# Routed experts: gathers ahead of the additions and casts on another engine; cross attention: a separate order for the opening

## The edit

In pass c, the casts of both row numbers go from GpSimd to VectorE; GpSimd's gather for a block is put out before, not after, the addition of an earlier block in the same step; GpSimd's register load for the addition's wait stands ahead of its other waits. ScalarE scales the rows for two blocks on ahead of the cast of the hidden rows. TensorE transposes the hidden rows after the first quarter of the next block's up product instead of ahead of it, and loads the register for the earlier expert later. In the last batch of the shared part, the low halves of the hidden rows are made on VectorE, GpSimd puts out that batch's table records without a break, and the first three gathers go out ahead of the last batch's addition to the output.

In pass a, the opening body gets a plan of its own: all four tiles of x and of the context are loaded at once into separate buffers, the biases are loaded by four DMAs of ScalarE's queue, the moments, the weight splits and the projections have other step numbers and banks, the bias strips and the mask are made in one go behind the moments, and the mask rows are stored within the first head group's turn. The diff is cut: hunks that only pass on `kind` or rename an index are left out.

```diff
...
@@ -118,6 +118,8 @@
         mask_words = o_un[:, 0:P].bitcast(I32)
         mask8 = o_un[:, 0:P].bitcast(U8)
         mask_stage = o_hi[:, 0, :]
+        x_spare = [sums[:, i, :] for i in range(2)]
+        c_spare = [a[:].rearrange("p g n -> p (g n)").bitcast(F32)[:, S:] for a in (o_hi, o_lo)]
         far_stage, far_hi, far_lo = den[0:NT * H, :], o_lo[0:NT * H, 0, :], o_lo[0:NT * H, 1, :]
 
         w_loaded = [sem(f"w_loaded{i}") for i in range(2)]
...
@@ -162,15 +166,29 @@
                 ((K, 0), run(32), 0), ((M, 2), [32], 2), ((V, 0), run(36), 1), ((Q, 1), run(40), 0), ((SP, 1), [40], 2),
                 ((K, 1), run(44), 1), ((V, 1), run(48), 0), ((M, 3), [48], 2), ((Q, 2), run(52), 1), ((SP, 2), [56], 2),
                 ((K, 2), run(56), 0), ((V, 2), [60, 60, 61, 61], 1)]
-        pieces = {j: at for j, at, _ in plan}
-        bank_of = {j: job_bank[i] for j, _, i in plan}
-        place = {j: i for j, _, i in plan}
+        first_plan = [((XT, 0), [4], 0), ((XT, 1), [5], 1), ((XT, 2), [6], 2), ((XT, 3), [7], 3), ((Q, 0), run(8), 4),
+                      ((CT, 0), [12], 5), ((CT, 1), [13], 0), ((CT, 2), [14], 1), ((CT, 3), [15], 2), ((K, 0), run(18), 3),
+                      ((V, 0), run(24), 1), ((Q, 1), run(28), 0), ((K, 1), run(32), 2), ((V, 1), run(36), 1), ((Q, 2), run(40), 0),
+                      ((K, 2), run(44), 2), ((V, 2), [50, 52, 54, 56], 1)]
+        places = job_bank + st_bank + [out_bank]
+        plans = {kind: {j: (at, i) for j, at, i in (first_plan if kind == "first" else plan)}
+                 for kind in ("first", "zero", "steady", "last", "end")}
+
+        def pieces(kind, j):
+            return plans[kind][j][0]
+
+        def place(kind, j):
+            return plans[kind][j][1]
+
+        def bank_of(kind, j):
+            return places[place(kind, j)]
+
         names = [j for j, _, _ in plan]
         ahead = [j for j in names if j[0] in (CT, XT) or j[0] in (Q, K) and j[1] < G3 or j[0] == V and j[1] < 3]
         late = [j for j in names if j[0] == O or j == (SP, G3)]
         present = {"first": ahead, "zero": [j for j in names if j not in late], "steady": names,
                    "last": [j for j in names if j not in ahead], "end": late}
-        done_order = {kind: sorted(js, key=lambda j: (pieces[j][-1], names.index(j))) for kind, js in present.items()}
+        done_order = {kind: sorted(js, key=lambda j: (pieces(kind, j)[-1], names.index(j))) for kind, js in present.items()}
         split_kinds = (CT, XT, Q, K)
         on_act = (V, M)
         ROUNDS = B - 2
...
@@ -222,8 +240,18 @@
             body("end", B, B % 2)
 
         STEPS = UNITS
-        MOMENTS = ((4, 7), (6, 9), (15, 18), (17, 20))
-        SPLITS = (10, 16, 23, 25)
+        MOMENTS = ((4, 5, 7), (6, 7, 9), (15, 16, 18), (17, 18, 20))
+        FIRST_MOMENTS = ((0, 0, 1), (1, 1, 2), (2, 2, 3), (3, 3, 4))
+        SPLITS, LOW_SPLITS = (3, 16, 22, 34), (4, 18, 24, 36)
+
+        def moments_at(kind):
+            return {"first": FIRST_MOMENTS, "zero": MOMENTS, "steady": MOMENTS, "last": (), "end": ()}[kind]
+
+        def x_tile(kind, t):
+            return x_spare[t - 2] if kind == "first" and t >= 2 else xn[:, t % 2, :]
+
+        def c_tile(kind, t):
+            return c_spare[t - 2] if kind == "first" and t >= 2 else cn[:, t % 2, :]
 
         block = ctx.enter_context(nc.Block())
 
@@ -261,17 +289,17 @@
 
             def body(kind, b, u):
                 more, own, late_too = kind in ("first", "zero", "steady"), kind in ("zero", "steady", "last"), kind in ("steady", "last", "end")
-                if more:
+                if kind in ("zero", "steady"):
                     for t in range(2):
-                        if kind != "first":
-                            sp.wait_ge(job_done, before(kind, b))
+                        sp.wait_ge(job_done, before(kind, b))
                         load(x, xn, x_loaded, b, t)
                         load(ctxt, cn, c_loaded, b, t)
                 if kind == "first":
-                    for n, w in enumerate((bq, bk, bv, bo)):
-                        for row in (0, DH):
-                            sp.dma_start(bstage[row:row + 1, n, :], w.rearrange("(a n) -> a n", a=1)).then_inc(b_loaded, 16)
+                    for t in range(NT):
+                        sp.dma_start(x_tile(kind, t), x[0, t * P:(t + 1) * P, :]).then_inc(x_first[t - 2] if t >= 2 else x_loaded[t], 16)
                     weights(0)
+                    for t in range(NT):
+                        sp.dma_start(c_tile(kind, t), ctxt[0, t * P:(t + 1) * P, :]).then_inc(c_first[t - 2] if t >= 2 else c_loaded[t], 16)
                     weights(1)
                     sp.dma_start(gate[:, 0:1], g_gate.rearrange("(a n) -> a n", a=1).broadcast_to([P, 1])).then_inc(const_loaded, 16)
                     for i in range(B):
@@ -296,24 +324,20 @@
                         keep(kind, b, b, G3, part)
                     for part in range(2):
                         stack(b, G3, part)
-                if more:
+                if kind in ("zero", "steady"):
                     for m, t in ((XT, 0), (XT, 1), (CT, 0)):
                         sp.wait_ge(job_done, upto(kind, b, (m, t)))
                         load(*((x, xn, x_loaded) if m == XT else (ctxt, cn, c_loaded)), b, t + 2)
                 if late_too:
                     store(0)
-                if more:
+                if kind in ("zero", "steady"):
                     sp.wait_ge(job_done, upto(kind, b, (CT, 1)))
                     load(ctxt, cn, c_loaded, b, 3)
                 if kind == "first":
-                    weights(2)
-                    weights(3)
-                    sp.wait_ge(mask_set, 1)
-                    sp.dma_start(mask_rows, mask_stage).then_inc(mask_stored, 16)
                     sp.dma_start(q_stack[MASK:MASK + 1, :, :], side_rows[0:1].unsqueeze(1).broadcast_to([1, H, S])).then_inc(sides_stored, 16)
                     sp.dma_start(k_stack[LOW:, :, :], side_rows[1:].unsqueeze(1).broadcast_to([P - LOW, H, S])).then_inc(sides_stored, 16)
                     sp.dma_start(q_stack[SIDE + 2 * NT:, :, :], side_rows[SIDE + 2 * NT - MASK:].unsqueeze(1).broadcast_to([P - SIDE - 2 * NT, H, S])).then_inc(sides_stored, 16)
-                    sp.wait_ge(mask_stored, 16)
+                    weights(2)
                 if late_too:
                     sums_of(2)
                     store(1)
@@ -323,7 +347,16 @@
                 for g in range(G3 if more else 0):
                     for part in range(2):
                         keep(kind, b, b + 1, g, part)
+                        if kind == "first" and g == 0:
+                            for i in range(2):
+                                sp.sem_inc((x_loaded, c_loaded)[part][i], 16)
+                            if part:
+                                sp.wait_ge(mask_stored, 16)
                         stack(b + 1, g, part)
+                        if kind == "first" and g == 0 and part == 0:
+                            sp.wait_ge(mask_set, 1)
+                            sp.dma_start(mask_rows, mask_stage).then_inc(mask_stored, 16)
+                            weights(3)
                     if kind == "first" and g == 0:
                         sp.dma_start(band[:], bands).then_inc(band_loaded, 16)
                     if kind == "first" and g == 1:
...
@@ -372,12 +405,16 @@
                         else:
                             pool.wait_ge(pooled, b * (NG * (GS - HG)) + adds(n - HG))
                             nc.gpsimd.tensor_tensor(acc[:, hh, :], acc[:, hh, :], mine, ALU.add).then_inc(pooled, 1)
-                    if kind in ("first", "zero", "steady"):
-                        for t, (_, at) in enumerate(MOMENTS):
-                            if step == at - 2:
-                                deviation(b, t)
-                    if kind == "first" and step in (MOMENTS[1][1], MOMENTS[2][1], MOMENTS[3][1], 3 * GS):
-                        strips_of((MOMENTS[1][1], MOMENTS[2][1], MOMENTS[3][1], 3 * GS).index(step))
+                    for t, (_, at, _) in enumerate(moments_at(kind)):
+                        if step == at:
+                            deviation(b, t)
+                    if kind == "first" and step == FIRST_MOMENTS[-1][1]:
+                        for g in range(2):
+                            load_strips(g)
+                        pool.wait_ge(const_loaded, 16 * (1 + B))
+                        nc.gpsimd.tensor_scalar(mask_stage, mask8, MASKED, None, ALU.mult).then_inc(mask_set, 1)
+                        for g in range(NG):
+                            strips_of(g)
                     g, off = divmod(step, GS)
                     g = (g - 1) % NG
                     if (SP, g) in present[kind]:
@@ -406,10 +443,6 @@
                     load_strips(g + 2)
 
             nc.gpsimd.memset(power[:], -0.5).then_inc(power_set, 1)
-            for g in range(2):
-                load_strips(g)
```

(127 more changed lines are left out.)

38 lines of the change are left out of this document (18 added, 20 removed).

## The program it belongs to

```python
# cross attention, 16 heads of 32
q = (layernorm(x) @ Wq + bq); k = ctx @ Wk + bk; v = ctx @ Wv + bv
attn = softmax(q @ k.T / sqrt(32) + rel_bias[clip(i - j)], masked by key)
x = x + tanh(g_xattn) * ((attn @ v) @ Wo + bo)
# feed forward block: z = self-attention result (kept in z_all), then
xn = rmsnorm(z) * w_ln2
shared = (silu(xn @ sWg) * (xn @ sWu)) @ sWd
p, i = top_k(softmax(xn @ Wgate + expert_bias), 2); p = p / p.sum()
routed = sum over the 2 chosen e of p_e * ((silu(xn @ Wg[e]) * (xn @ Wu[e])) @ Wd[e])
out = x + tanh(g_ffn) * (z + shared + routed)
```

## Where the time went without the edit

| what | before |
|---|---|
| median of 3 runs | 2498.39 us (2496.61 to 2503.72) |
| the profiled execution's own time | 2492.11 us |
| its span | 2490.3 us |
| PE (TensorE matmul) busy | 2193.2 us, 88% |
| DVE (VectorE) busy | 1506.9 us, 61% |
| ACT (ScalarE) busy | 1201.2 us, 48% |
| POOL (GpSimd) busy | 1401.2 us, 56% |
| addition to the output, POOL L1812 | 72 times, 1598 ns each, 144.1 us idle ahead of it |
| scaling of gathered rows, ACT L1927 | 72 times, 721 ns each, 192.9 us idle ahead of it |

### One profiled run, no edit

One profiled execution on the slowest core, in us unless ns is written; L12 is line 12 of the kernel. 1 busy time (PEld: TensorE's weight loads), 2 busy tenths in 40 slices (PEclk: granted clock), 3 DMA queues, 4 the chain that ended last, 5 costly groups with the idle time before them and its releaser, 6 DMA issues. The chain is left out here.

```text
span 2490.3 us, 50414 instructions
## 1 busy us (share of the span) xinstructions
PE 2193.2 (88%) x12864; PEld 977.9 (39%) x12865; DVE 1506.9 (61%) x4072; ACT 1201.2 (48%) x2316; POOL 1401.2 (56%) x1598
## 2 busy tenths in 40 slices
PE   3699999999999963899999999999948887898887
PEld 1233333333333211444444444444424443444443
DVE  4588888887888733656655566565526783333332
ACT  3255555555555433354544545455445653444443
POOL 3177767677676751365654655546534664555554
PEclk9899999999999986999999999999978898999999
DMA  4413223232232204452533524334234764555554
GB/s 155 151 48 111 90 87 109 72 107 96 86 116 71 71 26 130 140 147 86 151 118 111 147 90 146 116 118 130 80 107 86 165 148 91 97 93 93 94 92 79
DMA packets 221402, 264.60 MB, mean 106 GB/s; under 512 B 37400, under 2 KB 163468, under 8 KB 220852
## 3 DMA queue, kind: packets, MB, share of 16 engines
q1 hardware_dynamic: 197628, 212.81, 28.2%
q0 software_dynamic: 22976, 48.38, 11.3%
q10 hardware_dynamic: 520, 0.27, 0.0%
HBM read 162.12 MB, written 86.80 MB: 100 GB/s over the span
## 5 line engine op out<-in xcount | busy, mean ns | idle before, releaser
L464 ACT ACTIVATE a_pt<-a_bank 128x512 f32<-128x512 f32 x512 | 305.1, 597 | 361.2 <-DVE a_bank L567 349.2
L1345 DVE CUSTOM_DVE_ANT_0 b_bank<-b_bank,b_tri 128x256 f32<-128x256 f32 (+3 forms) x512 | 253.7, 498 | 322.2 <-PE b_bank L1483 319.8
L578 DVE CUSTOM_DVE_ANT_0 a_bank<-a_bank,a_strip 128x512 f32<-128x512 f32 x512 | 354.8, 693 | 21.5 <-PE a_bank L721 18.8
L1130 POOL TENSOR_TENSOR b_acc<-b_acc,b_pt 128x256 f32<-128x256 f32 (+2 forms) x384 | 271.7, 725 | 105.6 <-ACT b_pt L1219 88.9
L374 POOL TENSOR_TENSOR a_acc<-a_acc,a_pt 128x512 f32<-128x512 f32 x256 | 317.6, 1271 | 12.8 <-ACT a_pt L464 9.3
L567 DVE TENSOR_TENSOR a_bank<-a_bank,a_band 128x256 f32<-128x256 f32 (+1 forms) x512 | 205.9, 403 | 132.3 <-PE a_bank L708 130.5
L1219 ACT ACTIVATE b_pt<-b_bank 128x256 f32<-128x256 f32 (+2 forms) x384 | 143.3, 381 | 203.5 <-PE b_bank L1467 199.5
L721 PE MATMUL a_bank<-a_k_stack,a_q_stack 97*128 97x512 f16 x512 | 197.7, 387 | 17.5 <-DMA a_k_stack<-mask_rows 10.7
L708 PE MATMUL a_bank<-a_q_stack,a_k_stack 128*128 128x512 f16 x512 | 197.6, 387 | 15.4 <-ACT a_pt L464 11.4
L1812 POOL DMA_INDIRECT out_dram<-c_z,c_to_row x72 | 115.1, 1598 | 144.1 <-DMA out_dram<-c_z,c_to_row 117.0
L2203 DVE SCALAR_TENSOR_TENSOR c_hid<-c_th,c_bank 128x256 f32<-128x256 f32 x72 | 30.3, 421 | 229.6 <-ACT c_th L1954 228.2
(11 more groups left out here) (337 smaller groups left out, 5632.7 us busy)
## 6 DMA issues: line engine op xcount, KB each, us to landing
b_q_stack<-qk_rows SPq DMA_DIRECT2D x192, 128.0 KB, 2.7
a_q_stack<-qk_rows SPq DMA_DIRECT2D x96, 128.0 KB
a_k_stack<-qk_rows SPq DMA_DIRECT2D x96, 128.0 KB
b_k_stack<-qk_rows SPq DMA_DIRECT2D x96, 128.0 KB, 2.6
a_xn<-in_x SPq DMA_DIRECT2D x32, 256.0 KB, 2.6
a_cn<-in_ctx SPq DMA_DIRECT2D x32, 256.0 KB, 3.1
qk_rows<-a_qk_hi SPq DMA_DIRECT2D x64, 128.0 KB, 1.7
qk_rows<-a_qk_lo SPq DMA_DIRECT2D x64, 128.0 KB, 1.8
```

Source lines behind the costliest of these rows:

```text
L464: nc.scalar.activation(pt[:, n % SLOTS, :], st_bank[n % 2][:], ACT.Exp).then_inc(exped, 1)
L578: nc.vector.tensor_tensor_reduce(out=max_bank[step % 2][:], in0=max_bank[step % 2][:], in1=strip[:, g * HG + hh, at:at + S], scale=-1.0, s ...
L1130: nc.gpsimd.tensor_tensor(sums_of, sums_of, probs(n), ALU.add).then_inc(pooled, 1)
L1345: nc.vector.tensor_tensor_reduce(out=max_bank[step % 2][:, 0:w], in0=max_bank[step % 2][:, 0:w], in1=tri[:, at:at + w], scale=-1.0, scalar ...
```

## Expected

The prediction took GpSimd's sequence to bound the routed part, with TensorE binding after the change. Routed part, handover and opening summed to 2498 - 32 - 5 - 12 = 2449 us, with a range of 2428 to 2484 us.

## On the chip

The edit saved 3.1% of the run time.

The changed kernel takes 2420.22 us (median of 4 runs, 2416.28 to 2428.33) against 2497.5 us before (4 runs, 2493.34 to 2503.72): ratio 0.9691, 95% interval 0.9666 to 0.9716. That is 77 us less, where 49 us were forecast. The profiled span went from 2490.3 to 2418.0 us.

The account below looks back on a forecast made before the run.

Parts of the forecast that it names:

- What bounded the routed part: Routed part: GpSimd's own sequence, not TensorE, sets the pace of about 5.55 us for each of 72 blocks.
- the landing of the earlier addition: Routed part, other side: this landing holds each addition, pace stays 5.55 us, 2508 us in all; slower had chance 0.04.
- the pace that TensorE would set: Routed part: with GpSimd relieved, TensorE's 4.99 us per block binds; 5.05 us expected where experts run on.
- the forecast's own margin of 0.06 us: Routed part: the forecast's block pace of 5.05 us set against TensorE's busy time of 4.99 us.
- the routed term: Routed part: 0.5 us less on some 65 blocks, 32 us less in all.
- the handover: Shared to routed part: gathers ahead of the last output addition and fewer GpSimd operations give back 5 us.
- GpSimd's own time: Routed part: without both casts and the 0.79 us, register load moved, 1.8 us less, about 3.7 us per block.
- TensorE's and ScalarE's orders: Routed part: hidden transposes moved into the up product remove part of TensorE's remaining waits; within the 5.05 us per block.
- The opening: Opening, where TensorE waits 10.7 us for mask rows: earlier loads and an earlier mask save about 12 us.
- The blocks that still wait for a landing: Routed part: an expert's first blocks and left-over ones still wait, about 5.5 us each, partly hidden by four buffers.

## Review

### Why the direction and the bottleneck were right and the size was not

**What bounded the routed part: right.** The forecast read GpSimd's own sequence as the limit: casts, their semaphore latency, a register load behind waits, gather and addition, about 5.5 us per block, against the profile's word that the landing of the earlier addition ended the idle time. Moving only the register load ahead of the waits in the kernel before took the shortest idle time ahead of an addition in the middle of the loop from 1.63 to 1.00 us, the shortest round from 5.42 to 4.80 us and the kernel from 2500.28 to 2465.78 us. Putting only the casts back into the changed kernel cost 28.7 us. Putting all of GpSimd's sequence back, casts, load and order, took the whole routed gain away and more (2520.27 us). The profile of before alone couldn't settle it: the last additions, which the code does make wait for the landing before them, stand 5.5 to 5.6 us apart, the same pace as GpSimd's own round.

**The main cause of the 77 us.** GpSimd, whose shortest step from addition to addition was 5.42 us, needs 3.19 us at the least, and TensorE's 4.54 us sets the pace: the 72 routed additions stand 4.67 us apart, not 5.58, which is 64.5 us over the loop. Moving the casts away, with the gather ahead of the addition, is what does it. With the casts on VectorE the place of the register load is worth nothing: with the load put back behind the waits the kernel took 2420.5 against 2420.22 us, and its shortest step stayed at 3.18 us. With the casts on GpSimd the moved load is worth 34.5 us (interval 25 to 40 us), because it then shortens GpSimd's round by 0.6 us. Both together are worth no more than the casts alone. With the casts still there the gather's place was worth next to nothing: the shortest round was 4.80 us with it ahead of the addition and with it behind; with the casts gone no run tried it alone. The rest of the 77 us is the new opening's, 10 to 14 us.

**The step that failed: the pace that TensorE would set.** The forecast said that TensorE's 4.99 us would then bind, a busy time of 44.93 us shared among nine blocks, and expected 5.05 us per block and 32 us in all for the routed part, where 64.5 us were measured. The changed trace has blocks 4.54 us apart. A matmul is drawn 0.38 us long and its successor starts 0.215 us after it, so a busy time also counts up to 0.17 us of a wait that follows a matmul: a block of the kernel before took 5.50 us with 0.52 us marked idle, where its instructions need 4.54 us, so 0.44 us of waiting was counted as busy. Eighteen matmuls at 0.215 us are 3.9 us, and the six transposes take 0.65 us from start to next start. Counted by starts, and with the forecast's own margin of 0.06 us, the routed term would have been (5.55 - 4.6) x 65 = 62 us, and the sum about 2420 us. That this would meet the measured time is in part luck, as the handover, 5 us less in the sum, took 2.5 us more in the trace. By the Trainium skill, "Perfetto Trace Analysis" (opening note), matmul busy time is a bad measure of how close a kernel is to its limit, because matmuls are pipelined. The trace agrees: 4.99 us of busy time against 4.54 us of need. By the Trainium skill, "TensorE: Matmul & The Clock Gate" (Wait — 56ns, not 53.3ns?), back-to-back matmuls with 512 columns start 215.7 ns apart when warm; the trace agrees for the up and down products, whose matmuls have 512 columns, with 0.215 us at a granted clock of 1.00.

**GpSimd's own time: near.** The forecast was about 3.7 us per block; 3.19 us was measured. The forecast took off the two casts and the 0.79 us ahead of the gather, some 1.8 us. These three alone come to 1.75 us, so next to nothing was left for the idle time ahead of the addition, which fell from 1.63 to 0.30 us. As GpSimd was below TensorE's 4.54 us either way, this didn't touch the time.

**TensorE's and ScalarE's orders: a term that was worth nothing.** The forecast had the moved hidden transposes remove part of TensorE's waits. With both orders put back the kernel took 2417.34 us, the same. The 0.45 to 0.6 us waits of before are gone with the old orders too, once GpSimd is relieved. With GpSimd's old sequence the new orders did harm: 2520.27 us, 22 us above the kernel before although the new opening is worth 14 us, and additions 6.07 us apart, not 5.58. The likely path, read from the trace and not tried by itself, is that ScalarE then waits for a late gather ahead of the cast that the down product needs.

**The handover: given back and more.** The forecast was 5 us less. The first routed transposes come 3.2 us sooner relative to the shared part, which is no more than traces of like kernels differ by, but the first routed addition then takes 5.7 us longer to come. ScalarE's timeline after shows it:

```profile
2067.51 0.60 ACT L1969 ACTIVATE c_xt_hi<-c_bank 128x512 f16<-128x512 f32 x1
2074.19 0.72 ACT L1964 ACTIVATE c_z<-c_z,c_entry 128x512 f32<-128x512 f32 x1 [6.09 <-DMA c_z<-z_all,c_from_row]
2074.82 0.36 ACT L1987 ACTIVATE c_h_hi<-c_bank 128x256 f16<-128x256 f32 x1
```

The fourth gather stands behind the wait for all output additions of the shared part, and goes out at 2070.68 us; ScalarE waits 6.09 us for it with the hidden cast queued behind, and TensorE stands for 5.01 us. With the old orders of both engines the fourth gather was as late, but the hidden cast went ahead of the wait for it: the first addition came 15.5 us after the first transposes, not 19.8 us (two more traces with the new orders have 19.0 us each). Counted from the start of its own trace it came at 2080.6 us, no sooner than the 2080.0 us of the changed kernel, because the first transposes were 4.9 us later there (2065.09 against 2060.18 us). So the new orders cost about 4 of the 5.7 us, by putting the hidden cast behind a late gather. A gather put out sooner is the other way to get them back, which no run tested.

**The opening: right.** About 12 us were forecast from earlier loads and an earlier mask. The first exponential of the cross attention moved from 109.0 to 97.24 us, and the kernel with the old opening took 14.2 us more. A hole remains in the new order: from 40 to 60 us TensorE is busy 3.45 us, at a granted clock of 0.54, and ScalarE waits 13.5 us for the value weights, whose load stands at 39.30 us in the sync engine's queue behind a load of side rows that holds the queue from 13.34 to 39.26 us.

**The blocks that still wait for a landing: right, as far as the trace shows.** The forecast had the left-over blocks and the first ones of an expert at about 5.5 us each, partly hidden by the four buffers. The last addition still waits 3.72 us for the landing ahead of it, and the last two intervals are 5.5 and 5.3 us, where before they were 5.6 and 5.5 us. Inside the loop pairs of intervals of 5.4 to 6.7 us are followed by steps of 3.2 us, so the mean stays at 4.67 us, 0.13 us above TensorE's need.

### What to carry to other kernels

Read how long an engine needs from starts in a stretch where it never waits, not from its busy time: here 4.99 us per block of TensorE's busy time hid a need of 4.54 us. On an engine that works through small casts, register loads and DMA issues in order, sum the whole round, gaps too; where every gap repeats to a few hundredths of a microsecond it is likely the engine's own latency, whatever DMA the profile names behind it. Move small casts off an engine that sets the pace to one with room. While they have to stay, put a register load ahead of the wait for the cast and not behind it; here that was worth 34.5 us, and nothing once the casts were gone. Compare the start of a stage in two traces from an event of the same stage, not by the trace's own clock: two traces of like kernels were 5 us apart there.

### What the runs showed of the hardware that was not expected

- A register load on GpSimd behind a cast on GpSimd and the wait for it, and ahead of an indirect DMA, costs about 0.6 us per use (shortest idle time 1.63 against 1.00 us with the load ahead of that wait), and counts as idle time, never as busy. With the cast on VectorE the same place of the load costs nothing in the shortest step (3.18 us with the load behind the waits, 3.19 us with it ahead).
- A cast of 128 x 1 elements is drawn 0.76 us long on GpSimd where it starts under a running addition, of which 0.20 us lie behind that addition's end, and 0.20 us behind a gather. Another 0.79 to 0.80 us pass until the engine's own indirect DMA that needs it starts. The same cast takes 0.14 us on VectorE, and with the row numbers made there the gap ahead of the gather is 0.30 us.
- Moving work ahead in program order can turn a slow loop into a slower one: the same two orders left 2420 us unchanged with GpSimd relieved, and went with 6.07 us per block, not 5.58, with GpSimd loaded.
